# A hybrid layer on eight cores: shorter rotation tables, another order of the loads, deviations computed by GpSimd, the third norm one round later, and stage joins without two of their waits

### What does this kernel compute?

```python
# x: 16 sequences x 2048 tokens x 1024 features, float32
x = x + attn_a(layernorm(x))   # 16 heads of 64, rotation of q and k by tables, softmax, w_o
x = x + ffn(layernorm(x))      # complex product of the two halves with W_real, W_imag
x = x + attn_b(layernorm(x))   # one head of 1024, decay mask in 128-token blocks, softmax, Wproj
x = x + ffn(layernorm(x))

# rotation tables: theta = position * 10000 ** (2 * i / 64); cos(theta), sin(theta)
# W_real, W_imag: 512x512, einsum('abcd,cefg->abefdg', G1, G2)
# _layernorm: (x - mean) / sqrt(var + 1e-5)
```

### What was edited?

In the first front the reduction of the angles is done by two rounded multiples in place of 22 compare-and-subtract steps, the frequencies are constants, and VectorE starts on the tables before the statistics and places the statistics of eleven tiles between their steps. The tables go through a buffer in DRAM, with 2 stores and 8 loads. The weights are loaded in another order, and the ropes now come ahead of the 16 products. The reciprocal deviation is a power, computed by GpSimd, in all four stages; statistics of up to four tiles may be open in the front. Half of the small transfers of the first six ropes is issued by ScalarE. In the mix stage the third norm of a tile is done a round later. At two joins TensorE and ScalarE no longer wait for all engines; they wait for what they read. The third group of weights is loaded half-way through GpSimd's building of the feed-forward matrices, which before was finished first.

```diff
...
+                    for ab in range(1 if j < NPRE else 2):
...
-                    sy.wait_ge(sem["tabg"], 1)
-                    for blk in range(4):
-                        for rep in range(4):
-                            for src, off in ((cosg, 0), (sing, 8192)):
-                                sy.dma_start(out=fv(O_TAB + off + blk * 2048, 512, rep * 32, rep * 32 + 32),
-                                             in_=src[blk * 32:blk * 32 + 32, :]).then_inc(sem["tabl"], 16)
...
+                    for k, tab in ((1, sing), (0, cosg)):
+                        sy.wait_ge(sem["tabg"], 2 - k)
+                        sy.dma_start(out=tabscr[k], in_=tab).then_inc(sem["tabs"], 16)
+                        sy.wait_ge(sem["tabs"], 16 * (2 - k))
+                        for r in range(4):
+                            sy.dma_start(out=fv(O_TAB + k * 8192, 2048, r * 32, r * 32 + 32),
+                                         in_=AP(tabscr.tensor, k * 65536, [[512, 32], [16384, 4], [1, 512]])).then_inc(sem["tabl"], 16)
+                for j in range(NPRE):
+                    shuffle(j)
...
-                    sy.wait_ge(sem["bbv"], 1)
-                    sy.dma_start(out=bbscr[0:1, :], in_=bprow[:, :]).then_inc(sem["bbs"], 16)
-                for j in range(NPRE):
-                    shuffle(j)
-                if q == 0:
                     sy.wait_ge(sem["wvps"], 16)
...
+            def deviation(ab, slot):
+                k, r = ab * 4 + slot * 2, ab * 2 + slot
+                a = "ab"[ab]
+                g_.wait_ge(sem["st" + a], n.up("st" + a))
+                g_.tensor_scalar(out=rstd[:, r:r + 1], in0=mv[:, k + 1:k + 2], scalar1=float(EPS), scalar2=None,
+                                 op0=ALU.add).then_inc(sem["veps"], 1)
+                g_.wait_ge(sem["veps"], n.up("veps"))
+                return g_.tensor_tensor(out=rstd[:, r:r + 1], in0=rstd[:, r:r + 1], in1=cpool[:, 2:3], op=ALU.pow)
+            def deviation1(i):
+                ab, slot = i % 4 // 2, i % 2
+                deviation(ab, slot).then_inc(sem["rsl"], 1)
+                g_.wait_ge(sem["rsl"], n.up("rsl"))
+                k, r = ab * 4 + slot * 2, ab * 2 + slot
+                g_.tensor_scalar(out=nmr[:, r:r + 1], in0=mv[:, k:k + 1], scalar1=-1.0, scalar2=rstd[:, r:r + 1],
+                                 op0=ALU.mult, op1=ALU.mult).then_inc(sem["rs" + "ab"[ab]], 1)
...
-            for w in (1, 2, 4, 8, 16):
-                tw_mul(w)
-            g_.tensor_copy(out=tw[0:1, 0:32], in_=tw[0:1, 0:32]).then_inc(sem["freq"], 1)
             for q in range(SEQ):
                 if q:
                     load_group(0)
                 value_ones()
-                if q == 0:
-                    load_mat(O_YQ, wv_b, "pw0")
-                    load_mat(O_YQ + 16384, wp_b, "pw0")
-                load_group(1)
+                if q:
+                    load_group(1)
+                for i in range(NT):
+                    deviation1(i)
+                    if q == 0 and i == 3:
+                        g_.dma_start(out=bv(O_W, 4096), in_=wqkv_a[0, :, 0:4096]).then_inc(sem["wg0"], 16)
+                    if q == 0 and i == 7:
+                        load_mat(O_YQ + 16384, wp_b, "pwp")
+                    if q == 0 and i == 10:
+                        for k in range(4):
+                            g_.dma_start(out=AP(ar, O_YQ // 2 + k * 256, [[ARENA // 2, 128], [1024, 8], [1, 256]]),
+                                         in_=AP(wv_b.tensor, k * 256, [[8192, 128], [1024, 8], [1, 256]])).then_inc(sem["pwv"], 16)
+                    if q == 0 and i == 13:
+                        load_group(1)
...
+                        if kc == 2:
+                            g_.wait_ge(sem["qm"], 8)
+                            load_group(2)
...
-                for i in range(NT + 1):
+                for i in range(NT + 2):
+                    if i < NT:
+                        deviation(0, i % 2).then_inc(sem["rsa"], 1)
+                    if i >= 2:
+                        x_ = fv(XSLOT[(i - 2) % 4], 1024)
+                        g_.wait_ge(sem["nmb"], 16 * q + i - 1)
+                        g_.tensor_tensor(out=x_, in0=x_, in1=browb, op=ALU.add).then_inc(sem["pb"], 1)
                     if i < NT:
                         x_ = fv(XSLOT[i % 4], 1024)
                         g_.wait_ge(sem["nma"], 48 * q + 16 + i + 1)
                         g_.tensor_tensor(out=x_, in0=x_, in1=browf, op=ALU.add).then_inc(sem["pa"], 1)
...
+                    if 1 <= i <= NT:
+                        deviation(1, (i - 1) % 2).then_inc(sem["rsb"], 1)
...
+                    deviation(0, i % 2).then_inc(sem["rsa"], 1)
...
+            def leave():
+                stage[0] += 1
+                t.drain().then_inc(sem["fPE"], 1)
...
-                if q == 0:
-                    t.wait_ge(sem["pw0"], 128)
-                    for u in range(16):
-                        if u >= 2:
-                            t.wait_ge(sem["pcv"], u - 1)
-                        weight_product(O_YQ, O_YQ + 16384, u, 2 + u % 2).then_inc(sem["pcm"], 1)
...
+                t.wait_ge(sem["wg0"], 16 * n.up("wg0"))
...
+                if q == 0:
+                    t.wait_ge(sem["va"], 8)
+                    t.wait_ge(sem["pwp"], 64)
+                    t.wait_ge(sem["rep"], 1)
+                    for h in range(2):
+                        for c in range(8):
+                            i = mm(bank(h), bvrep[:, c * 128:(c + 1) * 128], mat(O_YQ + 16384, c, h * 512, 512), c)
+                    i.then_inc(sem["bb"], 1)
+                    for u in range(16):
+                        if u == 0:
+                            t.wait_ge(sem["pwv"], 64)
+                        if u >= 2:
+                            t.wait_ge(sem["pcv"], u - 1)
+                        weight_product(O_YQ, O_YQ + 16384, u, 2 + u % 2).then_inc(sem["pcm"], 1)
...
-                fence()
+                leave()
...
+                        if i == 0 or i == 12:
+                            t.wait_ge(sem["yt"], 32 * q + (32 if i else 31))
...
+                leave()
+                t.wait_ge(sem["qe"], n.at("qpm"))
+                t.wait_ge(sem["xf"], 32 * q + 16)
...
+                if i >= 4:
+                    v.wait_ge(sem["nma"], 48 * q + i - 3)
+                stats(fv(XSLOT1[i % 7], 1024), i % 4 // 2, i % 2)
+                n.up("rsa" if i % 4 < 2 else "rsb")
...
             def tables():
                 pos, ang, red, aux = tq_[0], tq_[1], tq_[2], tq_[3]
-                v.wait_ge(sem["tabi"], 6)
-                v.wait_ge(sem["freq"], 1)
+                v.memset(twt[0:32, 0:32], 0.0).then_inc(sem["tv"], 1)
+                v.wait_ge(sem["tv"], n.up("tv"))
+                for i in range(32):
+                    m = v.memset(twt[0:1, i:i + 1], FREQ[i])
+                link(m)
...
-                link(v.tensor_copy(out=red, in_=ang))
-                for k in range(21, -1, -1):
-                    M = float(np.float32(TWOPI_HI * np.float32(2.0 ** k)))
-                    link(v.tensor_single_scalar(out=aux, in_=red, scalar=M, op=ALU.is_ge))
-                    link(v.scalar_tensor_tensor(out=red, in0=aux, scalar=-M, in1=red, op0=ALU.mult, op1=ALU.add))
-                    if k in (18, 14, 10, 6):
-                        first_stats(0, 12 + (18 - k) // 4)
...
+                cnt = pos
+                link(v.tensor_scalar(out=aux, in0=ang, scalar1=float(INV2PI) / 2048.0, scalar2=TO_INT, op0=ALU.mult, op1=ALU.add))
+                link(v.tensor_scalar(out=aux, in0=aux, scalar1=-TO_INT, scalar2=None, op0=ALU.add))
+                link(v.scalar_tensor_tensor(out=red, in0=aux, scalar=-2048.0 * TP_A, in1=ang, op0=ALU.mult, op1=ALU.add))
+                link(v.scalar_tensor_tensor(out=red, in0=aux, scalar=-2048.0 * TP_B, in1=red, op0=ALU.mult, op1=ALU.add))
+                link(v.tensor_scalar(out=cnt, in0=red, scalar1=float(INV2PI), scalar2=TO_INT, op0=ALU.mult, op1=ALU.add))
+                link(v.tensor_scalar(out=cnt, in0=cnt, scalar1=-TO_INT, scalar2=None, op0=ALU.add))
+                link(v.scalar_tensor_tensor(out=red, in0=cnt, scalar=-TP_A, in1=red, op0=ALU.mult, op1=ALU.add))
+                link(v.scalar_tensor_tensor(out=red, in0=cnt, scalar=-TP_B, in1=red, op0=ALU.mult, op1=ALU.add))
+                link(v.scalar_tensor_tensor(out=cnt, in0=aux, scalar=2048.0, in1=cnt, op0=ALU.mult, op1=ALU.add))
+                link(v.scalar_tensor_tensor(out=red, in0=cnt, scalar=-float(D_HI), in1=red, op0=ALU.mult, op1=ALU.add))
+                link(v.scalar_tensor_tensor(out=red, in0=cnt, scalar=-float(D_LO), in1=red, op0=ALU.mult, op1=ALU.add))
                 link(v.tensor_tensor(out=aux, in0=red, in1=red, op=ALU.mult))
+                first_stats(0, 0)
+                first_stats(0, 1)
                 link(v.tensor_scalar(out=sing, in0=aux, scalar1=CS[10], scalar2=None, op0=ALU.mult))
...
                 for k in range(9, 0, -1):
```

(132 more changed lines are left out.)

77 lines of the change are left out of this document (10 added, 67 removed).

### Where does the old version spend its time?

The page is one execution under the profiler, slowest core; times in us unless marked ns, Lnnn a source line. Parts: engine busy times, 40 slices in busy tenths (PEclk is TensorE's granted clock), DMA queues, the critical chain, the costliest instruction groups (busy, mean ns, idle before and its releaser), DMA issues.

```text
span 2580.7 us, 46515 instructions; the slowest of 8 cores (2568.1 to 2580.7 us)
## 1 busy us (share of the span) xinstructions
PE 2241.2 (87%) x16030; PEld 1108.7 (43%) x16152; DVE 1333.5 (52%) x1808; ACT 1417.0 (55%) x1755; POOL 414.2 (16%) x406
## 2 busy tenths in 40 slices
PE   3759979999878997999964799999987799889997
PEld 3325535554334443444433355555533344344443
DVE  4747746666427553233344466666653655313344
ACT  5329969999942332222216399999998233322221
POOL 5038800000003331011120000000000323101111
PEclk8779989999989998999986899999998999999998
DMA  7444430003511210111135110100030312011111
GB/s 181 75 137 128 130 68 18 18 16 67 112 74 67 74 66 25 42 50 50 60 90 153 29 41 17 41 18 18 18 107 1 138 66 73 26 42 42 58 50 74
DMA packets 61552, 165.05 MB, mean 64 GB/s; under 512 B 13458, under 2 KB 29842, under 8 KB 59412
## 3 DMA queue, kind: packets, MB, share of 16 engines
q1 hardware_dynamic: 51028, 118.56, 13.5%
q0 software_dynamic: 10304, 43.52, 8.3%
HBM read 128.99 MB, written 39.33 MB: 65 GB/s over the span
## 4 chain that ended last, share of the span: by engine, by line
PE 68%; DVE 12%; issue 5%; POOL 4%; ACT 4%; DMA 3%; SPq 2%; DVEq 0%; ACTq 0%; POOLq 0%
PE ps L446 34%; PE ps L555 26%; PE ps L543 8%; DVE bnst L790 2%; DVE arena L819 2%; DMA arena<-x 2%; DVE arena L816 2%; ACT arena L1062 2%; POOL arena L393 1%; POOL arena L391 1%; SPq L198 1%; DMA arena<-bexp 1%; SPq L216 1%; ACT rstd L1054 1%; DVE arena L847 1%
## 5 line engine op out<-in xcount | busy, mean ns | idle before, releaser
L446 PE MATMUL ps<-arena 128*128 128x512 bf16 (+1 forms) x5014 | 1148.7, 384 | 126.3 <-ACT arena L1062 57.1
L1108 ACT ACTIVATE arena<-ps 128x1024 bf16<-128x1024 f32 x1024 | 998.6, 1025 | 167.3 <-PE ps L543 156.9
L555 PE MATMUL ps<-arena 64*128 64x512 bf16 (+1 forms) x7296 | 909.9, 359 | 36.4 <-DMA arena<-wqkv_a 17.5
L446 PEld LDWEIGHTS ps<-arena 128*128 128x128 bf16 x5136 | 473.0, 100 | 659.3 <-issue 175.4
L555 PEld LDWEIGHTS ps<-arena 64*128 64x128 bf16 x7296 | 393.1, 94 | 408.3 <-issue 266.7
L543 PE MATMUL ps<-arena 64*128 64x512 bf16 x2048 | 412.6, 384 | 46.1 <-DMA arena<-arena 25.9
L1054 ACT ACTIVATE rstd<-mv,cpool 128x1 f32<-128x1 f32 x128 | 37.4, 292 | 388.2 <-DVE mv L794 323.5
L925 DVE RECIPROCAL arena<-arena 128x512 f32<-128x512 f32 x64 | 214.6, 3353 | 6.6
L790 DVE BATCH_NORM_STATS2 bnst<-arena 128x6 f32<-128x512 f32 x256 | 164.6, 685 | 88.8 <-DMA arena<-x 45.3
L543 PEld LDWEIGHTS ps<-arena 64*128 64x128 bf16 x2048 | 122.1, 95 | 186.5 <-issue 123.2
L450 PE MATMUL ps<-identb,arena 128*128 128x128 bf16 x1024 | 86.7, 234 | 119.7 <-ACT arena L1083 92.2
(11 more groups left out here) (110 smaller groups left out, 1274.8 us busy)
## 6 DMA issues: line engine op xcount, KB each, us to landing
arena<-x SPq DMA_DIRECT2D x64, 512.0 KB, 4.2
arena<-arena SPq DMA_DIRECT2D x512, 32.0 KB, 1.9
xscr<-arena SPq DMA_DIRECT2D x32, 512.0 KB, 2.6
arena<-xscr SPq DMA_DIRECT2D x32, 512.0 KB, 3.3
out<-arena SPq DMA_DIRECT2D x32, 512.0 KB, 2.6
arena<-wqkv_a POOLq DMA_DIRECT2D x8, 1536.0 KB, 13.9
arena<-aexp POOLq DMA_DIRECT2D x32, 256.0 KB, 3.2
arena<-bexp POOLq DMA_DIRECT2D x32, 256.0 KB, 3.5
```

What stands on the lines that cost most here:

```text
L446: return t.matmul(out, lhsT, rhs, start=(c == 0), stop=(c == last), skip_group_check=True)
L555: i = t.matmul(banks[w], l_[hf * 64:hf * 64 + 64, :], r_[hf * 64:hf * 64 + 64, :], start=start, stop=stop, tile_position=(hf * 64, 0), ski ...
L1108: c.activation(out=bv(O_P + (k % 6) * 2048, 1024), in_=ps[:, b * 512:(b + 2) * 512], func=AF.Exp, scale=0.125).then_inc(sem["ex"], 1)
```

### How fast was the old version?

| what | value |
|---|---|
| time, median of 3 (lowest to highest) | 2585.65 us (2582.44 to 2882.42) |
| the profiled execution, its own time | 2582.32 us |
| its span, slowest core (all cores) | 2580.7 us (2568.1 to 2580.7) |
| busy: TensorE, ScalarE, VectorE, GpSimd | 2241.2, 1417.0, 1333.5, 414.2 us |
| first front, 0 to 60 us: TensorE busy, DMA share | 21.73 us, 0.77 |
| first front, 60 to 85 us: TensorE busy, DMA share | 10.27 us, 1.05 |
| first mix stage, 740 to 1000 us: TensorE busy | 233.69 us of 260 |
| second attention of the first sequence, 1000 to 1340 us: TensorE busy | 315.12 us of 340 |
| second front, 1340 to 1400 us: TensorE busy | 15.99 us of 60 |

### What happened to the run time?

Faster: a run takes 4.1% less time than it did.

The changed kernel takes 2478.54 us in the median (2475.28 to 2479.89), beside 2584.05 us for the kernel before on the same chip: a ratio of 0.9594, with a 95% interval of 0.9575 to 0.9613. The profiled execution has a span of 2478.1 us on its slowest core, in place of 2580.7.

A forecast was written before the change was run, and what follows sets the result against it. TensorE bounds the long stages, busy over nine tenths of the time; the change acts where it stands still. Terms of about 120 us together give 2465, set at 2472 as some meets the next limit; range 2435 to 2520 us.

The forecast's parts named there:

- First front: Before the first scores: tables and statistics end near 65 us, ropes near 98, scores start near 128; 48 us gained.
- Second front: TensorE's wait for the normalized tile: ScalarE loses three tiny steps a tile, 10 us gained, besides the shuffle's part.
- the shuffle: TensorE's wait of 13.4 us for the shuffle shortens at both fronts by 2 to 3 us each: 5 us.
- Third weight group: TensorE's one wait of 17.5 us goes, the group being loaded in the midst of the matrix building: 16 us.
- Joins: TensorE's two waits for VectorE at the joins, 16.3 us, shrink by about 12 us.
- Mix stages: 30 us taken back of the 57.1 behind ScalarE's copies, with no deviations there and the third norm a round later.
- The way to the slower side: GpSimd deviations take 5 us or queue: fronts lose 25 us each, mix stages 60 together; 2662 us; slower with 0.02.

### Why was the prediction right in the sum and wrong in two of its terms?

The kernel became 105 us faster (ratio 0.9594), where 113 us had been forecast: 2478.5 us measured, 2472 predicted. The main cause is that the deviations left ScalarE. With those of the mix stage and of the second attention alone put back on ScalarE the kernel took 2504.3 us, 28 us more by the ratios, nearly all of it in the mix stages. In the second front, which became 25 us shorter, the timeline shows the same cause for some 16 of them. Two tiles on ScalarE, before (norm, copy, then logarithm, exponential and scaled mean; 1400.36 to 1407.28 us is one pair):

```profile
1400.36 1.24 ACT L1083 ACTIVATE arena<-arena,nmr,rstd 128x1024 bf16<-128x1024 f32 x1
1401.50 1.00 ACT L1062 ACTIVATE arena<-ps 128x1024 bf16<-128x1024 bf16 x1
1402.41 0.28 ACT L1054 ACTIVATE rstd<-mv,cpool 128x1 f32<-128x1 f32 x1
1402.78 0.20 ACT L1056 ACTIVATE rstd<-rstd 128x1 f32<-128x1 f32 x1
1403.08 0.29 ACT L1078 ACTIVATE nmr<-nmean,rstd 128x1 f32<-128x1 f32 x1
1403.52 1.24 ACT L1083 ACTIVATE arena<-arena,nmr,rstd 128x1024 bf16<-128x1024 f32 x1
...
1407.28 1.24 ACT L1083 ACTIVATE arena<-arena,nmr,rstd 128x1024 bf16<-128x1024 f32 x1
```

and after (one pair from 1336.24 to 1340.79 us):

```profile
1336.24 1.28 ACT L1103 ACTIVATE arena<-arena,nmr,rstd 128x1024 bf16<-128x1024 f32 x1
1337.38 1.06 ACT L1086 ACTIVATE arena<-ps 128x1024 bf16<-128x1024 bf16 x1
1338.28 1.28 ACT L1103 ACTIVATE arena<-arena,nmr,rstd 128x1024 bf16<-128x1024 f32 x1
1339.41 1.07 ACT L1086 ACTIVATE arena<-ps 128x1024 bf16<-128x1024 bf16 x1
1340.32 0.65 ACT L1093 ACTIVATE arena<-ps 128x512 bf16<-128x512 f32 x1
1340.79 1.30 ACT L1103 ACTIVATE arena<-arena,nmr,rstd 128x1024 bf16<-128x1024 f32 x1
```

ScalarE follows one step on the next in both, so it sets the pace: 6.92 us a pair before, 4.55 after. That the deviations did this in the second front is read from the trace; they were not put back there alone. The 28 us and these 16 are, as an estimate, 44 of the 105, more than any other part of the change gave.

Term by term:

- **First front, 48 us forecast, 12 measured: wrong.** The prediction had tables and statistics end near 65 us, the ropes near 98, and the scores start near 128. The first step held: the tables ended at 53.1 us and the statistics at 65.2. The step that failed is the copy of the tables to their place. From the tables' arrival to the end of the ropes VectorE took 25 us (107.1 to 132.1), so the 33 us forecast from 65 to 98 left about 8 for the copy; it took 54 us (53.1 to 107.1). What followed the ropes took 32 us, near the 30 forecast. The sine table was finished near 36 us, yet its store was issued only at 52.3, behind the token loads in SyncE's queue; no run altered that order. The two stores then took 14.9 us to land and the eight loads 10.9 us, in the median, beside the weight loads, with the DMA engines' share at 0.80 up to 60 us and at 1.07 from 60 to 85. With the weights issued after the tables, these fell to 5.2 and 4.7 us, the tables were in place by 70.7, and 14 us were won; Wv came late then, by 12 us. What the prediction did not count is the front's transfers. The Trainium skill, DMA: Bandwidth & Descriptors, section Queues, rings and completion order, says that each DMA engine takes turns between the queues that it has work for, packet by packet; the stretched landings agree with that, though no run here shows the turns themselves.
- **Second front, 12.5 us forecast with the part of the shuffle (the small transfers after the ropes), 25 measured: undersized.** The direction and the reason were right. The steps taken off ScalarE were thought of as tiny, 10 us in all; with the handoffs between them they cost 2.37 us a pair of tiles (6.92 less 4.55). From the first transposes to the last the front took 39.9 us in place of 55.7. The wait for the small transfers before the scores fell from 12.4 to 6.1 us, where a fall of 2 to 3 us had been forecast. The products between the two took 25.7 us in place of 28.2, at a granted clock of 1.00 in place of 0.91.
- **Third weight group, 16 us forecast, 17.5 measured: right, for half a reason.** The prediction gave the whole wait to the place of the load, in the midst of the building. With the load put back behind the building only 5.7 us of waiting returned. The rest had gone, as far as start times tell, because the building starts earlier relative to the attention.
- **Joins, 12 us forecast, 17 measured.** With TensorE and ScalarE waiting for all engines at the two joins again the kernel took 17 us more, and 15.6 us of it stand as TensorE's waits for VectorE.
- **Mix stages, 30 us forecast, 28 measured: right in size, wrong in how it came about.** The prediction credited the later third norm and the freed ScalarE together. The freed ScalarE gave more than was forecast: TensorE's wait for ScalarE's copies fell by 45 us (57.1 to 11.8), and it was 54.5 us again with the deviations put back. (In that run the wait named next was gone, so its 28 us are the net of the two.) But 21 us went to a wait that the prediction did not have, for a VectorE addition (3.0 us before, 23.9 after). The later norm, as built, cost 12 us: with the norm and its addition back in their own round the kernel took 2463 to 2467 us. It cost because GpSimd's addition then starts just ahead of VectorE's second norm, which takes 2.75 us in place of 0.81. With that addition moved behind the next one, and the norm still later, the kernel took 2448.4 us, and TensorE's wait for the VectorE addition was 3.0 us again: so the later norm gains, some 15 us, but only with that addition out of its way. That TensorE is busy over nine tenths of the time in the long stages, as the prediction opens, is a little too high for the first mix stage: 265.6 of 300.8 us before, 0.88.
- **The way to the slower side did not come.** The prediction feared that GpSimd's power takes 5 us with its handoffs. One deviation on GpSimd took 0.22 and 0.57 us in the mix stages.

One part of the gain stands in no term. TensorE's products themselves took 2221.9 us in place of 2241.2, at a mean granted clock of 0.967 in place of 0.945. After its wait of 8.1 us at the first join, the kernel before ran the first 3.5 us of the mix stage at 0.50, which is 1.2 GHz; in the changed kernel TensorE stands idle there for 0.25 us and runs the first 5 us at 1.00, 2.4 GHz. In the first attention with its join 17.5 us for the weight group, 8.1 us for the join and 4.7 us of shorter products make up the 30 us won.

The second attention, where the prediction expected nothing, kept its time (301.8 and 302.1 us). The terms added up to 120 us and were cut to 113 for what would meet the next limit. That the sum came so close is in part luck: the first front fell short by some 36 us and the mix stages lost 21 us to a collision that the prediction did not have, and larger gains than forecast behind ScalarE, in the second front and in the first attention, with the 7 us that had been cut, came near to making that up.

The stretch of the second norm is what the Trainium skill, SBUF — State Buffer, section SBUF: two separate sides, describes: VectorE and GpSimd share a pair of ports, which a VectorE instruction in a two-port mode, or one with two inputs in SBUF beside a GpSimd instruction that reads SBUF, holds for its whole length or waits for while GpSimd holds it. This case agrees: GpSimd's addition started first, and the norm ended 0.54 us after it (825.08 and 824.53 us); that the norm is in a two-port mode no run here shows. With the deviations put back on ScalarE the norm was clear of it, and a small VectorE addition of two operands in SBUF met GpSimd's instead: it took 1.35 us in place of 0.40 and ended 0.28 us after it (819.83 and 819.55 us). VectorE's statistics and its additions with an input in PSUM were not stretched.

### What carries over to other kernels?

An engine that executes in order gives away more than its small steps' own time, when such a step waits for another engine ahead of work that is ready: look for the idle time before it and move it to an engine with room, as the deviations here (28 us in the mix stages; three steps of 0.77 us together cost 1.18 us a tile in the second front). When GpSimd gets large additions on SBUF, look at which VectorE instruction they start beside, and move the addition rather than the chain: one place in the program's order was worth 28 us. A table that is computed early is early only when its copy lands, so count the transfers of a front and order them by first use, with what the issuing queue still holds ahead of them.

### What did the runs show of the hardware?

- A normalizing step of VectorE on 128x1024 elements from SBUF to SBUF took 0.81 us alone and 2.75 us beside GpSimd's 2.33 us addition in SBUF. An addition of two 128x512 bf16 operands in SBUF took 0.40 us alone and 1.35 us beside it. Statistics and additions with a PSUM operand did not change (1.29 us a pair and 1.23 us).
- GpSimd's power of a 128x1 column took 0.57 us, and up to 1.00 us in the first front while VectorE worked on the tables.
- A store of 256 KB took 14.9 us (median) to land beside the weight loads, and 5.2 us when those had been put off.
